# Two windowed attention stages rebuilt in steps of two heads: 128 keys for every 64 queries, 64x64 score tiles, the mask added on TensorE

## The chip, the cores and the metric

The kernel runs on all 8 cores of one Trainium2 chip. Each core works alone on 2 of the 16 batch items with its own copy of the weights; nothing is exchanged. The metric is the device time of the slowest core in microseconds (us). Each core has TensorE (PE, with its weight loads as PEld), VectorE (DVE), ScalarE (ACT), GpSimd (POOL), and DMA queues that SyncE (SP) starts.

## What is computed

Six sublayers in a row, each on the normalised running x (256 tokens by 128 per item): a mixture of 8 experts (F0), attention A0, F0 again, a mixture of 64 small experts (F1), attention A1, F1 again. The change concerns A0 (16 heads of 64) and A1 (16 heads of 8, 4 key/value groups shared by 4 heads each, biases on q, k, v and the output). Both see only the last 64 keys. The reference of A0; A1's differs in what was just named, with `CONTEXT_LEN` = 64 as its window:

```python
        b, s, _ = x.shape
        qkv = jnp.einsum('bsd,de->bse', x, Wqkv)
...
        scale = DH ** (-0.5)
        scores = jnp.einsum('bhsd,bhtd->bhst', q, k) * scale
        i = jnp.arange(s)[:, None]
        j = jnp.arange(s)[None, :]
        mask = (j >= i - WIN + 1) & (j <= i)
        mask_value = -jnp.finfo(scores.dtype).max
        scores = jnp.where(mask[None, None], scores, mask_value)
        attn = jax.nn.softmax(scores, axis=-1)
        out = jnp.einsum('bhst,bhtd->bhsd', attn, v)
        out = out.transpose(0, 2, 1, 3).reshape(b, s, H * DH)
        return jnp.einsum('bse,ed->bsd', out, Wout)
...
    x = x + 0.5 * _L0_ffn_ref(_layernorm(x, axis=-1), L0_ffn_router_w, L0_ffn_w_fc, L0_ffn_w_proj, L0_ffn_shared_fc, L0_ffn_shared_proj)
    x = x + _L0_attn_ref(_layernorm(x, axis=-1), L0_attn_Wqkv, L0_attn_Wout)
```

## The kernel before

One program per core, written engine by engine, with semaphores. `PHASES = F0, A0, F0, F1, A1, F1`; each phase does items `it` 0 and 1 one after the other. Nothing reorders: each engine runs its list in the order in which the Python loops write it, and a wait holds up everything behind it on that engine.

An attention item walks over 16 heads `u`, one step each, `attention_item` of every engine. For a head of 256 queries in two tiles of 128 (tile 0 sees keys 0 to 127, tile 1 sees keys 64 to 255, so 192 of them):

- PE `scores_of` (L1583, L1585) writes the scores of two heads to banks 0 and 1, in row tiles of 64 (A0, plain fp32) or 32 (A1, where DVE rounds q and k into fp32r parts). A plain fp32 product has two records of each kind in the trace, an fp32r product one.
- DVE `mask_of` (L1162) adds the mask, scales, and takes the maximum, one operation and one read of the accumulator per tile, into `masked` in SBUF.
- ACT `exp_of` (L826) makes `probs` and sums from `masked`, two operations a head, each with a read of the accumulator.
- DVE `rsum_of` (L1176) two heads later; POOL `norm_of` (L666) scales `probs`.
- PE `turn_p` (L1594), `TURN_LAG` = 4 heads later, transposes three blocks of 128 keys (the block between the two tiles' own keys is kept zero on the outer side); DVE or ACT (`PT_ACT`) copies them to `pt` (L1172, L815).
- PE `pv_of_two` (L1617, L1619), 6 heads later, makes the outputs of two heads in two column tiles, banks 4 and 5 in turn; ACT `o_out` (L867) copies a full bank to `ot`, and `y_part` (L1560) projects.

Between these, the table `jobs` places the projections QK and V of this item or the next (`job_pe`, L1259 to L1261, banks 6 and 7); ACT (`job_act`, L839, L846, L856, L858) copies them out. In A1, POOL (`parts_of`, L658) and DVE (`qk_of`, L1182) then split q and k. Six QK/V jobs of A0's first item (`prelude`) stand among the last products of the F0 phase ahead. In the last steps of item 1 the next phase's normalisation (`xn`, L942, L1266), routing and first products are laid in. The copy of the last F phase's accumulator (`acc_out`, ACT) and its transposition (`turn_acc`, L1322) stand in the first steps.

Of the kernel before, what the change touches and what calls it, by code (L numbers as in the profile page):

```python
# [21 lines left out]
P = 128  # L22
# [109 lines left out]
class Attention:  # L132
# [5 lines left out]
    def __init__(self, kind, heads_a_chunk, dh, y_steps, y_step, xt_step, jobs, early=(), add_step=0):  # L138
# [3 lines left out]
        self.group = 2 * heads_a_chunk  # L142
# [6 lines left out]
    def at_step(self, it, u):  # L149

        return [(name, i, it + offset) for step, name, i, offset in self.jobs if step == u and it + offset < BATCHES]
# [4 lines left out]

    def order(self):

        jobs = [(name, i, 0) for name, i in self.prelude]
        for it in range(BATCHES):  # L160
            for u in range(HEADS):
                if it == 0 and u == self.xt_step:
                    jobs.append(("XT", 0, 1))
                jobs += self.at_step(it, u)
                if it == 1 and u == self.y_step:
                    jobs.append(("Y", 0, 0))
        return jobs + [("XT", 0, 2), ("Y", 0, 1)]

    def banks(self):

        placed, had = {}, {}
        for n, job in enumerate(self.order()):
            bank = 6 + n % 2
            if n < len(self.early) or job == ("XT", 0, 2):
                bank = 6
            if job == ("Y", 0, 1):
                bank = LAST_Y
            placed[job] = bank, had.get(bank)
            had[bank] = job
        return placed  # L180


A0 = Attention("A0", 2, DH0, 3, 9, 5, [
    (0, "QK", 4, 0), (1, "QK", 5, 0), (2, "QK", 6, 0), (3, "QK", 7, 0), (7, "V", 2, 0), (8, "V", 3, 0),
    (9, "QK", 0, 1), (10, "QK", 1, 1), (12, "QK", 2, 1), (13, "QK", 3, 1), (14, "V", 0, 1), (15, "V", 1, 1)])
A1 = Attention("A1", 4, DH1, 2, 10, 6, [
    (0, "QK", 2, 0), (3, "QK", 3, 0), (8, "QK", 0, 1), (9, "V", 0, 1), (12, "QK", 1, 1), (15, "V", 1, 1)],
    early=(10, 12, 13, 14), add_step=2)
# [17 lines left out]
A_STATS, A_RSTD, A_XN, A_XT, A_ROUTE = 13, 13, 15, 16, 17  # L206
A_UPS = {"A0": (18, 20), "A1": (18, 20, 21)}
A_ACTS = (20, 22)


GATE_ACT = {("F0", "F0"): 12, ("F0", "F1"): 12, ("F1", "F1"): 11, ("A0", "F0"): 18, ("A1", "F1"): 17}
GATE_SQRT = {("F0", "F0"): 13, ("A0", "F0"): 20}
# [6 lines left out]
}  # L219

PT_ACT = {"A0": ((), (13, 14, 15)), "A1": ((2, 5, 8, 11, 14), (2, 5, 8, 11, 13, 14, 15))}

# [5 lines left out]
def late(u, lag, ph, it):  # L228

    h = u - lag  # L230
    if 0 <= h < HEADS:
        return it, h
    if h < 0 and it:
        return it - 1, h + HEADS
    return None


def steps(it):

    return range(HEADS + (O_LAG if it == BATCHES - 1 else 0))  # L240

# [8 lines left out]
def build(nc, x_in, w0_in, router_in, wqkv_in, wout_in, w1_in, bias1_in, const_in, sel_in,  # L250
          wa1_in, bqk1_in, wo1_in, brow1_in, out):
    with ExitStack() as ctx:
# [39 lines left out]
        consts = place("consts", [P, P + 320 + E0], F32)  # L292
        ident, mask, iota8 = consts[:, 0:P], consts[:, P:P + 320], consts[:, P + 320:P + 320 + E0]
        ident_b = place("ident_b", [P, P], BF16)
# [50 lines left out]
        pt0 = place("pt0", [P, 4, 384], F32, region_d())  # L345
# [59 lines left out]
        probs_zeroed = sem("probs_zeroed")  # L405
# [33 lines left out]
        heads = dict(A0=HEADS, A1=HEADS)  # L439
        scores = Signal(sem("scores"), **heads)  # L440
# [1316 lines left out]
```

## Time and profile before

| | |
|---|---|
| runs of the kernel | 426.16 us median of 3 (425.01 to 437.82) |
| the profiled execution | 424.17 us; span of its slowest core (7) 422.2 us |
| spans of the 8 cores | 417.9 to 422.2 us |
| granted TensorE clock, mean | 0.963 to 0.980 |
| busy share of the span | PE 86%, PEld 76%, DVE 71%, ACT 67%, POOL 56% |
| A0, first scores to last output product | 94.8 to 157.3 us |
| A1, the same | 298.7 to 353.8 us |

The engines' busy shares overlap. A PE record is counted from its start to its modelled end, so records of one stream overlap; what one product costs is read from start to start.

### The profile page before, as it was taken

What the parts mean: (1) busy time and instruction counts of PE and PEld (TensorE: products, weight loads), DVE (VectorE), ACT (ScalarE), POOL (GpSimd) and SP (SyncE); (2) the same over time, 40 slices, a digit from 0 to 9 for tenths busy, and PEclk for the clock granted to TensorE, in tenths of its full rate; (3) what the DMA queues carried; (4) which work ended last, traced back from release to release, by engine and by line L of the source; (5) the groups of instructions that cost most, each with busy time, mean ns of one, the idle gap of its engine ahead of it and who ended that gap; (6) DMA issues with size and microseconds to landing.
All of it is one profiled execution on the core that took longest, in us unless ns stands there. A gap on an engine that the chain in (4) does not pass through costs nothing.

```text
span 422.2 us, 8610 instructions; the slowest of 8 cores (417.9 to 422.2 us)
## 1 busy us (share of the span) xinstructions
PE 362.4 (86%) x2868; PEld 318.9 (76%) x2868; DVE 298.8 (71%) x882; ACT 284.0 (67%) x671; POOL 235.9 (56%) x351
## 2 busy tenths in 40 slices
PE   1386879999999978896997998999989989898996
PEld 1286868997776757795997987989756657797995
DVE  3678967947646573897699688674768876868753
ACT  1366567758878455883888666766778967676773
POOL 3899799924434346969873064235557751134053
PEclk9999999999999999997898999899969999999999
DMA  7626402100000000222110100000000000000000
GB/s 190 149 87 187 131 2 74 47 31 2 2 2 4 0 2 3 74 77 68 45 57 1 28 1 2 2 0 2 2 2 0 3 2 2 1 2 0 14 2 13
DMA packets 7853, 13.80 MB, mean 33 GB/s; under 512 B 1313, under 2 KB 4130, under 8 KB 7810
## 3 DMA queue, kind: packets, MB, share of 16 engines
q1 hardware_dynamic: 7810, 13.26, 11.4%
q8 instruction: 23, 0.38, 0.3%
q14 instruction: 20, 0.16, 0.1%
HBM read 12.99 MB, written 0.26 MB: 31 GB/s over the span
## 4 chain that ended last, share of the span: by engine, by line
PE 42%; POOL 20%; DVE 19%; issue 12%; ACT 4%; DMA 1%; SPq 0%; DVEq 0%; POOLq 0%; ACTq 0%
PE bank L1259 9%; PE bank L1260 8%; PE bank L1261 8%; POOL xe L593 7%; POOL hhi L606 7%; PE bank L1594 4%; DVE hlo L1085 3%; DVE h_f L1133 3%; PE bank L1617 3%; PE bank L1465 2%; POOL w0hi L572 2%; PE bank L1583 2%; DVE xn L942 2%; PE bank L1560 2%; DVE masked L1162 2%
## 5 line engine op out<-in xcount | busy, mean ns | idle before, releaser
L728 ACT ACTIVATE r_f<-bank 128x512 f32<-128x512 f32 (+1 forms) x140 | 82.2, 587 | 29.6 <-PE bank L1261 28.0
L1085 DVE TENSOR_TENSOR hlo<-h_f,hhi 128x512 fp32r<-128x512 f32 (+1 forms) x108 | 84.3, 794 | 13.0 <-POOL hhi L606 10.9
L666 POOL TENSOR_SCALAR probs<-probs,rsums 128x128 f32<-128x128 f32 (+1 forms) x128 | 51.1, 412 | 44.1 <-DVE rsums L1176 43.8
L609 POOL TENSOR_TENSOR hlo<-h_f,hhi 128x512 fp32r<-128x512 f32 x32 | 42.1, 1320 | 50.4 <-ACT hhi L744 50.4
L1133 DVE TENSOR_TENSOR h_f<-bank,r_f 128x512 f32<-128x512 f32 x64 | 43.9, 689 | 34.8 <-PE bank L1465 31.8
L826 ACT ACTIVATE probs<-masked,negmax 128x128 f32<-128x128 f32 (+1 forms) x128 | 53.5, 421 | 19.1 <-DVE negmax L1162 18.6
L744 ACT ACTIVATE hhi<-h_f 128x512 fp32r<-128x512 f32 (+1 forms) x68 | 42.0, 618 | 34.8 <-DVE h_f L1133 33.9
L606 POOL TENSOR_SCALAR hhi<-h_f 128x512 fp32r<-128x512 f32 x72 | 54.4, 762 | 14.6 <-ACT h_f L736 14.4
L1162 DVE CUSTOM_DVE_ANT_0 masked<-bank,consts 128x128 f32<-128x128 f32 (+1 forms) x128 | 36.0, 319 | 34.6 <-PE bank L1585 34.1
L736 ACT ACTIVATE h_f<-r_f 128x512 f32<-128x512 f32 x72 | 45.4, 632 | 5.5 <-DVE hlo L1085 3.9
L593 POOL TENSOR_SCALAR xe<-xn,gate 128x128 f32<-128x128 f32 x64 | 45.1, 715 | 2.1 <-DVE gate L1015 2.1
L1259 PE MATMUL bank<-xehi,w0hi 128*128 128x256 f32 x128 | 38.8, 303 | 7.8 <-DVE xelo L1078 5.3
L1259 PE MATMUL bank<-hhi,w0hi 128*128 128x256 f32 x144 | 43.0, 299 | 0.6 <-ACT acc_sb L693 0.6
L1259 PE MATMUL bank<-hhi,w1hi 128*128 128x256 f32 x132 | 42.1, 319 | 0.8 <-ACT acc_sb L693 0.8
L1260 PE MATMUL bank<-hlo,w0hi 128*128 128x256 f32 x144 | 41.2, 286 | 0.0
L1259 PE MATMUL bank<-xthi,w1hi 128*128 128x256 f32 x132 | 39.3, 298 | 2.1 <-DVE w1lo L917 2.1
L1261 PE MATMUL bank<-hhi,w0lo 128*128 128x256 f32 x144 | 41.1, 286 | 0.0
L1260 PE MATMUL bank<-xtlo,w1hi 128*128 128x256 f32 x132 | 38.0, 288 | 0.0
L1261 PE MATMUL bank<-xthi,w1lo 128*128 128x256 f32 x132 | 37.8, 286 | 0.0
L577 POOL TENSOR_TENSOR rstd<-var,nhalf 128x2 f32<-128x2 f32 x12 | 9.5, 792 | 50.5 <-DVE var L937 50.5
L1260 PE MATMUL bank<-hlo,w1hi 128*128 128x256 f32 x132 | 36.8, 279 | 0.0
L1261 PE MATMUL bank<-hhi,w1lo 128*128 128x256 f32 x132 | 36.8, 279 | 0.0
(162 smaller groups left out, 1072.2 us busy)
## 6 DMA issues: line engine op xcount, KB each, us to landing
stage<-in_w SPq DMA_DIRECT2D x23, 384.0 KB, 3.2
stage<-in_wqkv SPq DMA_DIRECT2D x4, 384.0 KB, 3.7
wout<-in_wout SPq DMA_DIRECT2D x1, 512.0 KB, 5.1
sel<-in_sel SPq DMA_DIRECT2D x1, 384.0 KB, 6.3
stage<-in_wa SPq DMA_DIRECT2D x1, 384.0 KB, 3.2
x<-in_x SPq DMA_DIRECT2D x2, 128.0 KB, 5.0
wo<-in_wo SPq DMA_DIRECT2D x1, 256.0 KB
out<-x SPq DMA_DIRECT2D x2, 128.0 KB, 2.2
```

Source lines behind the costliest of these rows:

```text
L593: ins = nc.gpsimd.tensor_scalar(xe[:, q % 2, e, j, :], xn[:, it, j, :], gate[:, it, j, 2 * q + e:2 * q + e + 1], 1.0, ALU.mult, ALU.mult)
L606: nc.gpsimd.tensor_scalar(hi, h, 1.0, 1.0, ALU.mult, ALU.mult).then_inc(hi_made.by(g), 1)
L666: ins = nc.gpsimd.tensor_scalar(p, p, rsums[:, u % PR, t:t + 1], 1.0, ALU.mult, ALU.mult)
L728: nc.scalar.activation(r_f[:, g % RR, 0:n], bank[g % UPB][:, 0:n], func).then_inc(act_made.by(g), 1)
L736: nc.scalar.activation(h_f[:, g % HR, :], r_f[:, g % RR, :], ACT.Square).then_inc(h_made.by(g), 1)
L826: ins = nc.scalar.activation(dst, src, ACT.Exp, bias=negmax[:, u % PR, t:t + 1], scale=-1.0, accum_out=sums[:, u % PR, t:t + 1])
L1085: nc.vector.tensor_tensor(hlo[:, g % RING, 0:n], h_f[:, g % HR, 0:n], hhi[:, g % RING, 0:n].bitcast(F32), ALU.subtract).then_inc(lo_made.b ...
L1133: ins = nc.vector.tensor_tensor(h, bank[gate_bank(ph, it, c)][:], r, ALU.mult)
L1162: ins = nc.vector.tensor_tensor_reduce(out=MASKEDS[a.kind][:, u % MASKED_BUFS, cols], in0=bank[u % 2][:, cols], in1=mask[:, cols], scale=- ...
L1259: nc.tensor.matmul(o, whi, vhi, start=start, stop=False)
L1260: nc.tensor.matmul(o, whi, vlo, start=False, stop=False)
L1261: return nc.tensor.matmul(o, wlo, vhi, start=False, stop=stop)
```

## The change

A step `s` now takes a pair of heads `p`, 8 steps an item. Every block of 64 queries sees exactly 128 keys: queries 0 to 127 keys 0 to 127; queries 128 to 191 keys 64 to 191; queries 192 to 255 keys 128 to 255. So a head has 2 x 128 columns of scores, not 128 + 192.

```diff
-SUM_LAG = 2
-TURN_LAG = 4
-PV_LAG = 6
-O_LAG = 7
-MASKED_BUFS = 4
-EARLY_HEADS = 2
-PR = 8
+SUM_LAG = 1
+TURN_LAG = 3
+DRAIN = 3
+PR = 4
+PTR = 2
...
-A0 = Attention("A0", 2, DH0, 3, 9, 5, [
...
+A0 = Attention("A0", 2, DH0, 3, 3, 3, 0, [
+    (0, "QK", 2, 0), (1, "QK", 3, 0), (2, "QK", 4, 0), (3, "QK", 5, 0), (3, "V", 2, 0), (4, "QK", 6, 0),
+    (5, "QK", 7, 0), (5, "V", 3, 0), (6, "QK", 0, 1), (6, "QK", 1, 1), (7, "V", 0, 1), (7, "V", 1, 1)])
...
+        TURNED, SUMMED = 4, 5
...
+            def scores_of(ph, a, it, p):
...
+                if exp_done.past(ph, it, p - 1):
+                    pe.wait_ge(exp_done.sem, exp_done.at(ph, it, p - 1))
+                o = two[p % 2]
+                for h in range(2):
+                    nc.tensor.matmul(o[:, h, 0:256], ident_b, mask_b, start=True, stop=False)
+                for t in range(2):
+                    for h in range(2):
...
+                        for b in range(2):
+                            first = 64 * (b + 1) * t
+                            mm = nc.tensor.matmul(o[64 * b:64 * b + 64, h, P * t:P * t + P],
+                                                  q[:, P * t + 64 * b:P * t + 64 * b + 64], k[:, first:first + P],
+                                                  start=False, stop=(t == 1))
+                mm.then_inc(scores.sem, 1)
...
-                for t in range(BT):
-                    cols = slice(0, 128) if t == 0 else slice(128, 320)
-                    ins = nc.vector.tensor_tensor_reduce(
...
+                cols = two[p % 2][:, :, 0:256].rearrange("p h (t k) -> p h t k", t=2)
+                nc.vector.tensor_reduce(negmax[:, p % PR, :].rearrange("p (h t) -> p h t", h=2), cols, AX_X, ALU.max,
+                                        negate=True).then_inc(max_ready.sem, 1)
...
+                nc.gpsimd.tensor_tensor(probs, probs, rsums[:, p % PR, :].unsqueeze(2).broadcast_to([P, 4, P]),
+                                        ALU.mult).then_inc(p_ready.sem, 1)
...
+            def mid_of(ph, it, half, to, of):
+
+                sp.wait_ge(v_ready.sem, v_ready.at(ph, it, 2 * half + 2))
+                landed = mid_at(ph, it, half)[0]
+                sp.dma_start(to[0:64, :], of[64:128, 0, :]).then_inc(landed, 16)
+                sp.dma_start(to[64:128, :], of[0:64, 1, :]).then_inc(landed, 16)
...
-                for c in range(3):
...
+                for j in range(4):
+                    mm = nc.tensor.transpose(bank[TURNED][:, j * P:(j + 1) * P], PROBS[PHASES[ph]][:, p % PR, j, :], ident)
```

The rest of it, in words:

- The mask is a bf16 product of an identity with a mask of two 128-column halves, one per head, ahead of the score products, which add to it. `masked` is gone; ACT's `exp_of` reads the scores in PSUM, 4 operations of 128 columns a step. The scale goes into A0's q weights (`Q_PIECES`) and A1's q copy. The score banks are pairs (`two0`, `two1`); `scores_of(p)` waits for the exponentials of pair p - 2.
- A1 takes q and k in plain fp32 with 8 rows a head; `parts_of`, `qk_of`, and their tiles are gone. V's bias is added in the copy, no longer by a product (L1545).
- Every copy of a QK or V job moves from ACT to DVE (`job_dve`, up to two a step). All `pt` copies are on DVE, one of 512 columns a pair. POOL scales a pair in one operation of 512 columns.
- The transposed blocks have one bank (4), the outputs one bank (5): `pv_of` of the first pair of a chunk group waits for the copy `o_out` of the group before.
- `pv_of` has three parts of 128, 64 and 64 queries; the middle one takes `mid0` or `mid1`, values of keys 64 to 191, which two DMAs on SP assemble from `v` (halves of A0's v: 64 partitions x 2 KB each). SP's queue holds these waits behind the first four pieces of F1's weights.
- `prelude` of A0 has four jobs, not six; two QK jobs move into the stage. A1's first `max_of` stands ahead of the last `lo_of` of F1, its first `scores_of` ahead of the last product; `turn_acc` stands in A1's step 1, and the ACT copy ahead of it behind the first pair's exponentials.
- A0's weights come in 6 pieces of 512 columns, not 4 of 768. The constants shrink from 456 to 136 columns.

On TensorE, in the middle of A0's first item, this is what one round over two heads was (the names are tiles; `consts` holds the identity, `xthi`, `xtlo` the input's parts):

```order
L1583 MATMUL bank<-qk_98 128x128 x2
L1585 MATMUL bank<-qk_98 128x192 x2
L1594 MATMUL bank<-consts,probs_106 128x128 x3
L1259 MATMUL bank<-xthi,wqkv_hi 128x256
L1260 MATMUL bank<-xtlo,wqkv_hi 128x256
L1261 MATMUL bank<-xthi,wqkv_lo 128x256
L1259 MATMUL bank<-xthi,wqkv_hi 128x256
L1260 MATMUL bank<-xtlo,wqkv_hi 128x256
L1261 MATMUL bank<-xthi,wqkv_lo 128x256
L1594 MATMUL bank<-consts,probs_106 128x128 x3
L1617 MATMUL bank<-pt_99,v_104 64x256 x2
L1619 MATMUL bank<-pt_99,v_104 64x128 x2
```

At the same place in the changed kernel, one step, where L1545 is the mask, L1556 the scores, L1567 the transposes and L1595 the outputs:

```order
L1567 MATMUL bank<-consts,probs_107 128x128 x4
L1236 MATMUL bank<-xthi,wqkv_hi 128x256
L1237 MATMUL bank<-xtlo,wqkv_hi 128x256
L1238 MATMUL bank<-xthi,wqkv_lo 128x256
L1236 MATMUL bank<-xthi,wqkv_hi 128x256
L1237 MATMUL bank<-xtlo,wqkv_hi 128x256
L1238 MATMUL bank<-xthi,wqkv_lo 128x256
L1545 MATMUL two<-consts_b 128x256 x2
L1556 MATMUL two<-qk_98 64x128 x8
L1595 MATMUL bank<-pt_99,v_104 64x128 x2
L1595 MATMUL bank<-pt_99,mid_105 64x64 x2
L1595 MATMUL bank<-pt_99,v_104 64x64 x2
```

Six transposes became four, four score products became two mask products and eight of half the width, four output products became six.

On VectorE one head of A0 had these rows before:

```order
L1162 ISA masked_107,negmax<-bank,consts 128x128
L1162 ISA negmax 128x1
L1162 ISA masked_107,negmax<-bank,consts 128x192
L1162 ISA negmax 128x1
L1176 RECIPROCAL rsums<-sums 128x2
L1172 COPY pt_99<-bank 128x384
```

A step of two heads with two jobs (step 5) has these now:

```order
L1121 COPY pt_99<-bank 128x512
L1139 COPY qk_98<-bank 128x512
L1156 COPY v_104<-bank 128x512
L1113 TENSOR_REDUCE negmax<-two 128x4
L1128 RECIPROCAL rsums<-sums 128x4
```

The maximum now stands behind the step's job copies, which ScalarE made before.

## Rows read from the trace of the kernel before

**Rows 1.** Busy time by window: start:end, length, PE, PEld, DVE, ACT, POOL (records), clock, DMA, GB/s.

```profile
94.80:157.30 62.50, 59.55 (x497) 44.67 (x496) 40.08 (x226) 43.93 (x161) 27.04 (x67) 1.00 0.01 2
298.70:353.80 55.10, 49.57 (x388) 34.75 (x386) 42.31 (x225) 44.80 (x166) 31.66 (x73) 0.94 0.01 1
```

**Rows 2.** Busy time by window, columns as in Rows 1: A1's start, and the stretch behind.

```profile
299.00:309.00 10.00, 7.17 (x51) 5.41 (x50) 8.05 (x42) 8.26 (x30) 5.06 (x11) 0.97 0.00 1
309.00:317.00 8.00, 7.96 (x47) 5.67 (x48) 4.47 (x25) 5.40 (x22) 4.03 (x9) 0.61 0.01 2
```

**Rows 3.** Timeline of PE, A0, two heads: start us, length, engine, line, operation, records.

```profile
109.95 0.49 PE L1583 MATMUL bank<-qk 64*128 64x128 f32 x4
110.28 0.49 PE L1585 MATMUL bank<-qk 64*128 64x192 f32 x4
110.70 0.55 PE L1594 MATMUL bank<-consts,probs 128*128 128x128 f32 x3
111.01 0.36 PE L1259 MATMUL bank<-xthi,wqkv_hi 128*128 128x256 f32 x1
...
111.80 0.49 PE L1594 MATMUL bank<-consts,probs 128*128 128x128 f32 x3
112.23 0.65 PE L1617 MATMUL bank<-pt,v 128*64 128x256 f32 x4
112.71 0.39 PE L1619 MATMUL bank<-pt,v 128*64 128x128 f32 x4
113.03 0.49 PE L1583 MATMUL bank<-qk 64*128 64x128 f32 x4
```

**Rows 4.** Timeline of PE, A1, two heads.

```profile
330.06 0.33 PE L1583 MATMUL bank<-qk 32*128 32x128 f32 x2
...
330.46 0.88 PE L1594 MATMUL bank<-consts,probs 128*128 128x128 f32 x6
331.26 0.63 PE L1617 MATMUL bank<-pt,v 128*32 128x256 f32 x4
331.72 0.39 PE L1619 MATMUL bank<-pt,v 128*32 128x128 f32 x4
```

**Rows 5.** Timeline of PE in F1: two bf16 products of 256 columns.

```profile
282.35 0.39 PE L1465 MATMUL bank<-cwt,sel 96*128 96x256 bf16 x2
...
282.70 0.28 PE L1260 MATMUL bank<-hlo,w1hi 128*128 128x256 f32 x1
```

**Rows 6.** Timeline of the weight loads (PEld) at Rows 3's output products.

```profile
112.22 0.20 PEld L1617 LDWEIGHTS bank<-pt,v 128*64 128x64 f32 x4 [0.17 <-issue]
```

**Rows 7.** Groups by line and shape: count, busy us, mean ns, idle before and releaser.

```profile
L1133 DVE TENSOR_TENSOR h_f<-bank,r_f 128x512 f32<-128x512 f32 x64 | 43.9, 689 | 34.8 <-PE bank L1465 31.8 <-ACT r_f L728 3.0
L1038 DVE TENSOR_REDUCE e_a<-bank 128x128 f32<-128x256 f32 x4 | 1.7, 416 | 0.8 <-PE bank L1288 0.8
L609 POOL TENSOR_TENSOR hlo<-h_f,hhi 128x512 fp32r<-128x512 f32 x32 | 42.1, 1320 | 50.4 <-ACT hhi L744 50.4
```

**Rows 8.** Timeline of ACT in A0: the two exponentials of one head.

```profile
111.42 0.40 ACT L826 ACTIVATE probs<-masked,negmax 128x128 f32<-128x128 f32 x1 [0.76 <-DVE negmax L1162]
...
111.82 0.44 ACT L826 ACTIVATE probs<-masked,negmax 128x192 f32<-128x192 f32 x1
```

**Rows 9.** Timeline, start of A1: table load, then TensorE's longest wait there.

```profile
299.95 1.28 ACT L826 ACT_TABLE_LOAD   x1 [0.96 <-DVE negmax L1162]
...
307.61 0.33 PE L1583 MATMUL bank<-qk 32*128 32x128 f32 x2 [1.62 <-DVE negmax L1162]
```

**Rows 10.** Timeline of PE at the end of A0: last scores, then a wait.

```profile
146.99 0.49 PE L1583 MATMUL bank<-qk 64*128 64x128 f32 x4 [0.49 <-DVE negmax L1162]
...
151.39 0.41 PE L1266 MATMUL bank<-consts,xn 128*128 128x128 f32 x2 [1.06 <-DVE xn L942]
```

**Rows 11.** The page's DMA issues: count, KB each, median us from issue to landing.

```profile
x<-in_x SPq DMA_DIRECT2D x2, 128.0 KB, 5.0
```

More of the change, by code:

```diff
@@ L160, in order @@
         for it in range(BATCHES):
-            for u in range(HEADS):
-                if it == 0 and u == self.xt_step:
+            for s in range(STEPS):
+                if it == 0 and s == self.xt_step:
                     jobs.append(("XT", 0, 1))
-                jobs += self.at_step(it, u)
-                if it == 1 and u == self.y_step:
-                    jobs.append(("Y", 0, 0))
+                now = self.at_step(it, s)
+                if it == 1 and s == self.y_step:
+                    now = now[:1] + [("Y", 0, 0)] + now[1:]
+                jobs += now
         return jobs + [("XT", 0, 2), ("Y", 0, 1)]
     def banks(self):
-        placed, had = {}, {}
-        for n, job in enumerate(self.order()):
+        placed, had, n = {}, {}, 0
+        for job in self.order():
             bank = 6 + n % 2
-            if n < len(self.early) or job == ("XT", 0, 2):
+            n += 1
+            if len(placed) < len(self.early) or job == ("XT", 0, 2):
                 bank = 6
-            if job == ("Y", 0, 1):
-                bank = LAST_Y
+            if job[0] == "Y":
+                bank = 7 if job[2] == 0 else LAST_Y
+            if ("Y", 0, 0) in placed and job[0] != "Y":
+                bank = 6
             placed[job] = bank, had.get(bank)
@@ L763, in tail @@
                     if not a.early:
[L764 to L767 removed]
+                        acc_out(ph, it)
             def pieces_hi(ph, it, step):
@@ L1109, in tail @@
                     x_add(ph, it, TAIL)
+                elif not is_ffn(nxt) and not ATTENTION[PHASES[nxt[0]]].early:
+                    for name, i in ATTENTION[PHASES[nxt[0]]].prelude:
+                        job_dve(nxt[0], ATTENTION[PHASES[nxt[0]]], 0, name, i)
             def f0_item(ph, it):
@@ new lines, in attention_item @@
+                    for name, i, item in jobs[:1]:
+                        job_pe(ph, a, item, name, i)
+                    if it and 0 <= s - a.y_step < a.y_steps:
+                        y_part(ph, a, it - 1, s - a.y_step)
+                    for name, i, item in jobs[1:]:
+                        job_pe(ph, a, item, name, i)
+                    if it:
+                        for c, when in enumerate(A_UPS[a.kind]):
+                            if s == when:
+                                if c == 0:
+                                    pe.wait_ge(xt_lo.sem, xt_lo.at(ph + 1, 0, 1))
+                                    pe.wait_ge(exp_done.sem, exp_done.at(ph, it, STEPS))
+                                up_of_tokens(ph + 1, 0, c)
@@ L1742 @@
         "wa1": wa1, "bqk1": bqk1, "wo1": wo.reshape(HEADS * 32, D), "brow1": brow1,
+        "bv1": bv.reshape(P),
     }
```

565 lines of the change are left out of this document (253 added, 312 removed), and 4 rows, old and new, of the table GATE_DVE.

## The prediction, made before the changed kernel had run

> **What bounds the kernel now.** I read busy time by window first. In A0's 62.50 us TensorE is busy for 59.55, VectorE for 40.08, ScalarE for 43.93, GpSimd for 27.04 [rows 1]: A0 is bound by TensorE. A1 is less clear: TensorE 49.57 of 55.10, ScalarE 44.80, VectorE 42.31 [rows 1]. Its TensorE time is swollen: from 309 to 317 us the granted clock is 0.61 [rows 2], so 8.0 x 0.39 = 3.1 us of work were lost between the two levels, 2.4 and 1.2 GHz, right after a start in which TensorE was busy for only 7.17 of 10 us. I then read TensorE's timeline start to start, since lengths of records overlap. Two neighbouring heads cost in A0: scores 109.95 to 110.70 = 0.75; transposes 110.70 to 111.01 and 111.80 to 112.23 = 0.74; outputs 112.23 to 113.03 = 0.80; together 2.29 us [rows 3]. In A1: 330.06 to 330.46 = 0.40; 330.46 to 331.26 = 0.80; outputs by A0's figure 0.80; together 2.00 [rows 4]. There are 16 such pairs in each stage, 36.6 and 32 us.
>
> The rows show how packed tiles behave. The four records of 128 columns in the score group (two heads, two records each) take 0.33 us [rows 3]. Output products of 256 columns take 0.48 us for four records, of 128 columns 0.32 with the change of tiling behind them [rows 3]. So two tiles run side by side: a round of 128 columns costs about 0.11, of 256 about 0.21 (0.48 less an entry of 0.05, halved), and of 192 about 0.16. The score group is then 2 x 0.11 + 2 x 0.16 = 0.54 of streaming, and 0.75 - 0.54 = 0.21 for entering and leaving its tiling.
>
> **TensorE, part by part.** Scores: eight products, four tiles for each half of the queries, two records each. If all four tiles run side by side that is 4 rounds of 0.11 and 0.21 for the tiling, 0.65. No row has four tiles at once; the nearest are two row tiles and two column tiles, each concurrent [rows 3]. The other bound is one column tile after the other, 4 rounds more, 0.65 + 0.44 = 1.09. I take 0.65, since neither direction of packing costs anything in the rows. The mask: two bf16 products of 256 columns. Two such and one fp32r product take 282.35 to 282.70 = 0.35 [rows 5]; less 0.11 for the third leaves 0.24. Transposes: four for six, 0.74 x 4/6 = 0.49. Outputs: the 256-column rounds (2 x 0.21) become two of 128 (0.11) in whole and four of 64 columns at about 0.055: 0.80 - 0.42 - 0.22 + 0.22 + 0.22 = 0.60. A 64-column round could be held up by its weight load, but four loads finish within 0.20 us [rows 6]. Sum 0.65 + 0.24 + 0.49 + 0.60 = 1.98. **A0 saves 0.31 x 16 = 5.0 us. A1, which had fp32r scores, saves 0.02 x 16 = 0.3 us.** The two QK jobs that leave A0's prelude (6 fp32r products each) only move from one full stretch of TensorE into another: zero.
>
> **The other engines per step.** ScalarE: one exponential of 128 columns with its accumulator read takes 111.42 to 111.82 = 0.40 [rows 8], four 1.6; every second step in A0 has an output copy besides, by VectorE's figure for such a pass at most 0.69 [rows 7]. That is 2.0 on average, no more than a TensorE step without a job; with a QK job (0.7) TensorE's is 2.7. Reading PSUM in place of SBUF I cost at nothing. VectorE: the maximum over 512 columns has no row. Below, 256 columns reduce in 0.416; above, twice that, 0.83; the plain two-operand pass over 512 PSUM columns is 0.689, and I take 0.69 [rows 7]. The `pt` copy of 512 columns I put at the same 0.69. With up to two job copies of 0.69 and a reciprocal a step costs 1.6 to 3.0: hidden behind TensorE, though the maximum now waits behind the copies. Without that cover a late maximum would be paid in full, 0.7 for each job copy, in about 20 steps. GpSimd: one two-operand pass over 512 columns, 1.32 [rows 7], hidden, but at the ends on the path.
>
> **Waits.** A step is coarser. After a pair's scores come maximum 0.7, exponentials 1.6, reciprocal 0.2, scaling 1.3, then the transposes: 3.8 us. A lag of three steps gives that room in the middle (outputs 0.6 and two whole steps of at least 2.0 lie between), not at the start. In A0 the first `turn_p` and the `xn` ahead of it come late: +0.6. Bank 5 is alone: an output group waits for the copy of the last one. The copy starts behind the exponentials of its step, 0.7 + 1.6 after the step's scores, and ends 0.6 later, at 2.9; the next group begins 2.0 after the scores in a step without a job, 2.7 or more with one. I take one short step in A0, one in A1, 0.9 each. A wait that goes: at A0's end TensorE waits 1.06 for `xn` [rows 10], whose statistics now stand two steps ahead; A1's end is written alike. From last scores to last outputs it was 157.3 - 147.0 = 10.3 us [rows 1, 10], six heads behind; now the tails of three pairs (1.1 each), routing and `xn` (0.8), first products (1.4) and a part of the 3.8 us that they don't cover make about 7.3. Of these 3.0 us 1.3 are already counted in the cheaper rounds; 1.7 remain, and the same in A1.
>
> A1's start: TensorE now waits for the last `lo_of` behind the first maximum (0.7 + 0.7), then for `acc_out` behind a table load of 1.28 [rows 9] and four exponentials (1.6). Scores are done two pairs later than before by about 1.8 us; against it goes most of the 1.62 wait [rows 9], since POOL and DVE no longer split q and k: +0.8 net. The clock loss of 3.1 us I leave as it is. In A0 half a microsecond of short waits in its middle goes with the fewer handovers.
>
> SP's queue: the `mid` DMAs pass only piece loads whose buffers free later. The tightest one follows V's last copy in step 5 of item 1; behind that copy stand scores and outputs of step 5 (1.5), step 6 (2.0) and step 7 up to its outputs (1.4), 4.9 us. The slowest issue of 128 KB took 5.0 at the crowded start [rows 11], and the queue is idle here, so I cost it at zero, at most 2 us in four places. The smaller constants and A1's work taken from F1's end: -0.5.
>
> **Sum.** A0: -5.0 + 0.6 + 0.9 - 1.7 - 0.5 = -5.7. A1: -0.3 + 0.9 - 1.7 + 0.8 = -0.3. Elsewhere -0.5. Together -6.5. Walking both stages step by step with the same figures gives more for A0's middle, since steps with long jobs hide waits that a sum counts: -8. I take -7, against the execution that gave the durations, 424.2 us, of which 422.2 are span. That is 417; it lay 2.0 below the median of the runs shown and 0.8 below their fastest, so I stay at 417.5.
>
> **Rivals.** *Column tiles one after the other.* The two 64-query blocks of a head share their rows of the array. Each step then has 4 rounds more: 0.44 x 32 = 14.1, and 417.5 + 14 = 431.5, slower than before. It decides from a score group of 0.65 + 0.23 on, where the gain of 7 is gone. Against it: output products share all rows between two column tiles and still run paired [rows 3]. *Weight loads in turn.* If loads onto the same rows cannot overlap, each of the 4 rounds waits one load of 0.05 (0.20 for four [rows 6]) more: 0.2 x 32 = 6.4, so 424, no change. The Trainium skill, "TensorE: Matmul & The Clock Gate", Part 3, "The mechanism", has loads overlapping running products only where the row group differs, which speaks for this rival. By that rule the time would be this 424. Against it stands that four loads onto the same rows, for two column tiles, end within 0.20 us and their products run paired [rows 3, 6]. *Coarse steps leave waits.* If the maximum behind the copies and the 3.8 us chain cost 0.3 a step more, 32 x 0.3 = 9.6: 427. For it: the waits in A1's start; against: TensorE is busy for 109.1 of the 117.6 us of both stages [rows 1]. *More than forecast.* If A1's start keeps TensorE busy enough that no half clock follows (3.1) and bank 5 never waits (1.8), with the walk's 1: 411.6.
>
> **Numbers.** Forecast (411 to 422.5) 0.52; more than forecast 0.13; loads in turn 0.08; coarse waits 0.14; column tiles in turn 0.13. The range leaves out a tenth at each end: 408 to 430. About 2% is what a measurement of this kernel can tell from no change, 417.6 on the fast side and 434.7 on the slow one. Faster by over 2%: half of the first (0.27) and the second, 0.40. Slower by over 2%: the upper part of column tiles and of coarse waits, 0.13. Within 2%: 0.47.
>
> **What would show it.** Score groups of 0.65 us and mask pairs of 0.24, start to start; A0's window near 57 us with the two jobs in it, A1's near 55; ScalarE's exponentials 1.6 a step without long waits for `negmax`; waits of L1595 for `ot`; the clock behind A1's start. Wrong if score groups are above 0.85, if a step in the middle of A0 is not 2.0 plus its jobs, if `negmax` heads ScalarE's waits and TensorE waits for exponentials, or if `mid` is waited for.

## The result, and the profile after

| | before | after |
|---|---|---|
| median of the runs shown | 425.59 us (4 runs, 423.82 to 437.82) | 435.77 us (4 runs, 435.03 to 441.43) |
| ratio after to before | | 1.028, 95% interval 1.017 to 1.040 |
| the profiled execution | 424.17 us, span 422.2 | 435.03 us, span 433.2 (core 7) |
| granted TensorE clock, mean | 0.963 to 0.980 | 0.932 to 0.948 |

The changed kernel is slower by about 10 us. The interval lies above 1 but includes 1.02, so a loss of more than 2% is likely and not certain. The forecast was 417.5 with a range to 430. Some executions of any kernel are slower on one die at a lower clock; medians and spreads here include them, ratios leave them out.

Busy time by window of the changed kernel: A0, A1, the time between, the time behind (columns as in [rows 1]).

```profile
94.70:161.00 66.30, 59.53 (x702) 48.56 (x700) 44.25 (x105) 29.45 (x140) 19.05 (x19) 0.90 0.07 17
302.70:365.00 62.30, 54.95 (x631) 42.78 (x631) 38.67 (x101) 29.74 (x138) 18.04 (x18) 0.78 0.01 3
161.00:302.70 141.70, 124.55 (x996) 118.58 (x992) 106.09 (x214) 98.39 (x171) 80.33 (x96) 0.96 0.09 28
365.00:433.20 68.20, 58.83 (x495) 54.82 (x491) 42.47 (x81) 42.87 (x76) 21.25 (x17) 1.00 0.02 5
```

Against [rows 1] A0 grew by 3.8 us and A1 by 7.2; the rest did not. TensorE is busy for the same 59.5 us in A0 although its program is shorter, and the clock beside it is 0.90, not 1.00. In A1 it is 0.78, not 0.94. ScalarE has 29 us of work where it had 44.

PE's timeline in A0, one step with its jobs around it (columns as in [rows 3]):

```profile
128.22 0.39 PE L1545 MATMUL two<-consts_b 128*128 128x256 bf16 x2
128.54 0.67 PE L1556 MATMUL two<-qk 64*64 64x128 f32 x16
129.14 0.44 PE L1595 MATMUL bank<-pt,v 128*64 128x128 f32 x4
129.41 0.28 PE L1595 MATMUL bank<-pt,mid 128*64 128x64 f32 x4
129.52 0.29 PE L1595 MATMUL bank<-pt,v 128*64 128x64 f32 x4
129.74 0.66 PE L1567 MATMUL bank<-consts,probs 128*128 128x128 f32 x4
130.15 0.36 PE L1236 MATMUL bank<-xthi,wqkv_hi 128*128 128x256 f32 x1
```

Start to start: masks 0.32 with the change of tiling, eight score products (sixteen records) 0.60, outputs 0.60, transposes 0.41; together 1.93 us where 1.98 was forecast. At full clock a step costs what was forecast.

So where is the time? I cut each stage into three stretches by the starts of product groups in PE's timeline: the *start*, from the first scores to those of the fifth pair; the *middle*, to the last pair's scores; the *drain*, to the last output group. Starts of score products are meant, the masks ahead of them count as the stretch before. In brackets stands the work lost to the lower clock: 1 less the granted clock, times the length of the stretch.

| us (lost) | A0 start | middle | drain | A1 start | middle | drain |
|---|---|---|---|---|---|---|
| before, core 7 | 11.1 (0) | 41.0 (0) | 9.5 (0) | 12.9 (1.6) | 32.1 (1.8) | 9.2 (0) |
| after, core 7 | 14.8 (1.7) | 37.4 (0) | 13.3 (5.1) | 15.6 (5.7) | 32.2 (2.8) | 13.9 (4.9) |
| after, core 2 | 13.2 (0) | 37.4 (0) | 9.7 (0) | 16.0 (6.2) | 31.8 (2.3) | 13.8 (5.1) |

A0's middle is 3.6 us shorter over 11 steps, 0.33 a step. What was lost was lost at the ends and, in A1, in the part of the middle into which the fall of its start runs: 20 us of work on core 7 against 3.4 before. Core 2 runs the same program, and in A0 its clock held. Windows of core 7, then of core 2:

```profile
150.00:160.00 10.00, 9.22 (x64) 8.24 (x62) 4.26 (x18) 3.00 (x12) 3.02 (x3) 0.51 0.00 1
304.00:308.00 4.00, 2.31 (x15) 2.04 (x15) 1.85 (x5) 1.89 (x9) 0.00 (x0) 0.89 0.00 0
308.00:316.00 8.00, 7.40 (x67) 5.19 (x66) 5.98 (x16) 3.28 (x17) 2.79 (x3) 0.50 0.00 1
316.00:324.00 8.00, 8.00 (x74) 6.10 (x74) 3.81 (x8) 3.01 (x16) 2.08 (x2) 0.50 0.01 2
324.00:328.00 4.00, 4.00 (x69) 3.23 (x61) 2.64 (x7) 1.64 (x9) 1.05 (x2) 0.97 0.02 7
```

```profile
150.00:156.00 6.00, 4.84 (x55) 4.09 (x55) 4.48 (x21) 1.76 (x6) 1.90 (x2) 1.00 0.00 1
```

The kernel before fell to 0.5 in A1's start for about 7 us [rows 2]; the changed one stays at 0.50 (1.2 GHz) for 16 us there, although TensorE is busy for 8.00 of 8.00 us in the second half, and falls in both drains too. Each fall stands behind waits of TensorE. These are the longest in A0, then in A1 (engine, what, line, releaser: us in total, times, longest):

```profile
PE bank L1595 <- ACT ot L819: 2.2, 2, 2.0
PE bank L1236 <- DVE xtlo L897: 1.8, 1, 1.8
PE bank L1530 <- ACT ot L819: 1.0, 1, 1.0
PE bank L1243 <- DVE xn L891: 0.9, 1, 0.9
```

```profile
PE bank L1595 <- DVE pt L1121: 1.9, 2, 1.2
PE bank L1595 <- ACT ot L819: 1.8, 2, 1.6
PE two L1236 <- DVE hlo L1034: 1.4, 1, 1.4
```

The one of 2.0 us, ahead of the outputs of pair 4, is the clearest. VectorE's timeline, then ScalarE's, then PE's:

```profile
145.62 0.41 DVE L1165 TENSOR_TENSOR x<-bank,x 128x256 f32<-128x256 f32 x1
146.06 0.49 DVE L877 BATCH_NORM_STATS2 stats<-x 128x6 f32<-128x128 f32 x2
146.59 0.25 DVE L882 BATCH_NORM_AGGREGATE mv<-stats 128x2 f32<-128x6 f32 x2
146.87 0.17 DVE L886 TENSOR_SCALAR var<-mv 128x2 f32<-128x2 f32 x1
146.95 0.69 DVE L1113 TENSOR_REDUCE negmax<-two 128x4 f32<-128x512 f32 x1
```

```profile
147.67 0.37 ACT L808 ACTIVATE probs<-two,negmax 128x128 f32<-128x128 f32 x1 [1.59 <-DVE negmax L1113]
...
149.06 0.61 ACT L819 ACTIVATE ot<-bank 128x512 f32<-128x512 f32 x1
```

```profile
147.16 0.67 PE L1556 MATMUL two<-qk 64*64 64x128 f32 x16
149.81 0.44 PE L1595 MATMUL bank<-pt,v 128*64 128x128 f32 x4 [1.98 <-ACT ot L819]
```

The addition and six small operations stand ahead of the maximum, four exponentials ahead of the copy, and the one output bank waits for that copy.

Two theories remained. **Clock:** the extra time is work done at 1.2 GHz. **Waits:** the chains through VectorE, ScalarE and GpSimd are longer, and the slow products only lie in their gaps.

### The profile page after: what moved, and what is told of

The parts are those of the page before. It is cut to its first block, busy times and chain, and to the rows that moved or that the text cites. A ratio compares the mean times of both kernels' runs of the same rounds, so it can differ in the third digit from the quotient of the medians.

```text
span 433.2 us, 8969 instructions; the slowest of 8 cores (427.2 to 433.2 us)
## 1 busy us (share of the span) xinstructions
PE 368.5 (85%) x3308; PEld 331.6 (77%) x3308; DVE 301.3 (70%) x640; ACT 250.7 (58%) x612; POOL 210.5 (49%) x247
## 4 chain that ended last, share of the span: by engine, by line
PE 43%; DVE 22%; POOL 16%; issue 11%; ACT 6%; DMA 1%; SPq 0%; DVEq 0%; POOLq 0%; ACTq 0%
POOL xe L613 7%; PE two L1236 7%; PE two L1237 6%; PE two L1238 6%; POOL hhi L626 6%; DVE hlo L1034 4%; PE bank L1595 4%; PE two L1556 4%; PE bank L1567 4%; DVE h_f L1085 3%; PE bank L1436 2%; DVE xn L891 2%; ACT probs L808 2%; PE bank L1530 2%; PE bank L1236 2%
## 5 line engine op out<-in xcount | busy, mean ns | idle before, releaser
L727 ACT ACTIVATE r_f<-two 128x512 f32<-128x512 f32 (+1 forms) x140 | 82.1, 587 | 31.9 <-PE two L1238 30.5
L808 ACT ACTIVATE probs<-two,negmax 128x128 f32<-128x128 f32 x128 | 45.3, 366 | 53.6 <-DVE negmax L1113 53.3
L626 POOL TENSOR_SCALAR hhi<-h_f 128x512 fp32r<-128x512 f32 x72 | 54.3, 760 | 14.9 <-ACT h_f L735 14.8
L1236 PE MATMUL two<-xehi,w0hi 128*128 128x256 f32 x128 | 39.0, 304 | 6.5 <-DVE xelo L1027 5.0
L1236 PE MATMUL two<-hhi,w1hi 128*128 128x256 f32 x132 | 42.1, 319 | 2.2 <-DVE hlo L1034 1.4
L1236 PE MATMUL two<-hhi,w0hi 128*128 128x256 f32 x144 | 43.3, 300 | 0.7 <-ACT acc_sb L692 0.7
L1236 PE MATMUL two<-xthi,w1hi 128*128 128x256 f32 x132 | 39.9, 302 | 2.1 <-DVE w1lo L865 2.1
L1238 PE MATMUL two<-hhi,w0lo 128*128 128x256 f32 x144 | 41.4, 287 | 0.0
L1237 PE MATMUL two<-hlo,w0hi 128*128 128x256 f32 x144 | 41.3, 287 | 0.0
L1237 PE MATMUL two<-xtlo,w1hi 128*128 128x256 f32 x132 | 38.6, 292 | 0.0
L1238 PE MATMUL two<-xthi,w1lo 128*128 128x256 f32 x132 | 38.3, 290 | 0.0
```

The source lines that it names most:

```text
L626: nc.gpsimd.tensor_scalar(hi, h, 1.0, 1.0, ALU.mult, ALU.mult).then_inc(hi_made.by(g), 1)
L727: nc.scalar.activation(r_f[:, g % RR, 0:n], bank[g % UPB][:, 0:n], func).then_inc(act_made.by(g), 1)
L808: ins = nc.scalar.activation(PROBS[PHASES[ph]][:, p % PR, j, :], src, ACT.Exp, bias=negmax[:, p % PR, j:j + 1], accum_out=sums[:, p % PR, ...
L1236: nc.tensor.matmul(o, whi, vhi, start=start, stop=False)
L1237: nc.tensor.matmul(o, whi, vlo, start=False, stop=False)
L1238: return nc.tensor.matmul(o, wlo, vhi, start=False, stop=stop)
```

## The experiments

All start from the changed kernel. The tables give the slowest core of each profiled execution.

**1. Fill the waits.**

```diff
+            def fill(key, b):
+                for _ in range(FILL.get(key, 0)):
+                    nc.tensor.matmul(bank[b][:, 0:256], ident_b, mask_b, start=True, stop=True)
...
+                            pe.wait_ge(x_added.sem, x_added.at(ph, 0, 1))
+                            fill((a.kind, it, s, "pv"), 7)
```

> The changed kernel with products that nobody reads (bf16, 256 columns, 0.11 us each at full clock) put on TensorE at the sixteen places where it stands waiting in the two attention stages, 7 to 18 of them, about as long as each wait. Nothing else moves. Theory C (clock): the extra time is work done at 1.2 GHz; by the windows of the changed kernel 66.3 x 0.10 = 6.6 us were lost so in A0 and 62.3 x 0.22 = 13.7 in A1, before 0 and 3.1. Filled waits keep the clock near 1.00 in both stages, and most of 17 us comes back where TensorE is the bound: 8 to 14 us less than the changed kernel's 435.8, so 422 to 428. Theory W (waits): the ends of the stages are chains over VectorE, ScalarE and GpSimd, whose operations keep their length; the slow products only lie in gaps that were there anyway. Then the clock rises and the time falls by less than 4 us, 432 to 436.

Measured: 429.2 us (4 runs, 428.1 to 430.6), ratio to the kernel before 1.010 [1.009, 1.012].

| us (lost) | A0 start | middle | drain | A1 start | middle | drain |
|---|---|---|---|---|---|---|
| filled, core 2 | 13.2 (0) | 37.4 (0) | 12.5 (0) | 12.0 (0) | 30.3 (0) | 15.9 (3.4) |

6.6 us less, a little short of the range of the clock theory and well past that of the waits. A1's start is 3.6 us shorter with nothing but useless products added. The drains are too long for a reason of their own: A0's took 9.7 us on those cores where the clock held unaided, 12.5 here, so my filling was longer than the waits.

**2. The same with the filling cut to the waits.**

```diff
-        FILL = {..., ('A0', 1, 8, 'pv'): 10, ('A0', 1, 9, 'pv'): 14, ('A0', 1, 10, 'pv'): 14, ...}
+        FILL = {..., ('A0', 1, 8, 'pv'): 7, ..., ('A1', 1, 7, 'pv'): 14, ('A1', 1, 8, 'pv'): 7, ('A1', 1, 9, 'pv'): 5, ...}
```

> As the first filled kernel, the order of the changed kernel untouched, but no filling where its trace showed that it was longer than the wait (A0's last two outputs, A1's y part), and 14 products at A1's outputs of pair 4, where a wait of 1.83 us was left. Theory C: with the clock full everywhere in the stages, A0 takes 13.2 + 37.4 + 9.7 = 60.3 us (start, middle, drain, as on those cores of the changed kernel where the clock was full there) and A1 11.95 + 29.75 + about 10.5 = 52.2, against 65.4 and 61.6 on the slowest core. That is 14 us less than 435.8, 421 to 424, on the level of the kernel before. If theory W holds for what is left, the time stays above 427.

Measured: 422.5 us (11 runs, 421.0 to 429.9), ratio 0.993 [0.991, 0.996]. On every core A0 took 13.2, 37.4, 9.7 and A1 12.0, 30.3, 10.9, with no loss. Windows of core 6, A0 and A1:

```profile
95.20:155.50 60.30, 59.45 (x746) 48.11 (x746) 43.48 (x101) 29.06 (x140) 18.81 (x19) 1.00 0.08 19
299.40:352.70 53.30, 50.07 (x684) 39.29 (x685) 37.51 (x99) 29.62 (x138) 18.05 (x18) 1.00 0.01 3
```

The order of all other work is untouched, every wait has its chain as before, and 13 us are gone. This decides for the clock.

**3. Fill A1's start alone**, three waits.

> Filling in the three waits of A1's start alone (before the last product of F1 13, before the accumulator is turned 5, before xn is turned 8), nothing in A0 or in A1's drain. Theory C: A1's start and middle take 11.95 + 29.75 = 41.7 us on every core, where the changed kernel took 47.7 to 49.3, so 6 to 7 us less, 429 to 430; A0 and both drains keep what they lose. Theory W: less than 2.5 us, since the chain through the maximum, the exponentials and the copy of the accumulator stays.

Measured: 429.7 us (4 runs, 428.8 to 430.9), ratio 1.010 [1.005, 1.015].

| us (lost) | A0 start | middle | drain | A1 start | middle | drain |
|---|---|---|---|---|---|---|
| core 2 | 14.7 (1.7) | 37.4 (0) | 13.3 (5.1) | 12.0 (0) | 30.3 (0) | 13.9 (5.1) |

Nearly half of the effect (6.1 of 13.2 us) comes from 26 small products in three waits of one start, as the clock theory had it.

**4. V2 one step later**, where the second wait (1.8 us for `xtlo`) stood.

```diff
-    (0, "QK", 2, 0), (1, "QK", 3, 0), (2, "QK", 4, 0), (3, "QK", 5, 0), (3, "V", 2, 0), (4, "QK", 6, 0),
+    (0, "QK", 2, 0), (1, "QK", 3, 0), (2, "QK", 4, 0), (3, "QK", 5, 0), (4, "QK", 6, 0), (4, "V", 2, 0),
```

> The one job V2 of A0's first item moves from step 3, where it waits 2.1 us for xtlo in its bank, to step 4. Theory W: the 2.1 us are saved, at most, and TensorE finds other work: 1 to 2 us less, 434. Theory C: the half clock from 106 to 109.7 goes too (1.8 us of work lost), so 3 to 4 us less, 432; nothing changes in A1.

Measured: A0's start is 11.2 us on all eight cores in place of 13.2 or 14.8, and the middle, which now holds V2, is still 37.4. So 2.0 us were wait and 1.5 clock, where the clock had fallen. The whole kernel shows less of it: 435.4 us (4 runs, 432.2 to 438.9), ratio 1.029 [1.023, 1.034]. The metric is the slowest of 8 cores, and which one that is depends on the falls that are left.

**5. Side work behind the maximum** in steps 6 and 7 of item 1.

```diff
-                    if s == stats_at:
-                        stats_of(*nxt, 0)
...
                     if summed and s <= STEPS:
                         rsum_of(ph, *summed)
+                    if it:
+                        if s == a.y_step + a.y_steps:
+                            y_of(ph, a, it - 1)
+                        side(s, nxt, stats_at, xn_at)
```

> In item 1 VectorE's addition of item 0's output, the statistics and xn of the next phase (steps 6 and 7) stand behind the step's maximum and reciprocal, not ahead of them; GpSimd's rstd likewise behind the scaling. The maximum of pair 6 started at 146.95 behind 1.3 us of such work, and pair 6's exponentials hold up the copy of bank 5 for which the outputs at 149.81 waited 2.25 us. Theory W: that stall shrinks by 1.3 us in A0 and as much in A1, and with it most of the two drains: 2 to 3 us less than the changed kernel, 433. Theory C: if the shorter stall keeps the clock up through the drains, 4 to 8 us less, 428 to 432; if the clock still falls, no more than 1.

A miss for both theories: 442.6 us (4 runs, 441.9 to 452.8), ratio 1.043 [1.041, 1.045]. The drains did not shrink (12.2 to 12.4 us in A0 where 3.4 were lost, as with other kernels of the same loss; A1 14.3 against 13.8), since `xn` came later by what the maximum gained. And core 6 spent a whole stretch of A1 at the lower clock:

```profile
306.00:340.00 34.00, 33.31 (x284) 25.51 (x284) 17.80 (x42) 12.80 (x66) 9.03 (x9) 0.51 0.01 4
```

Its A1 middle took 39.5 us for 32. This edit touches nothing ahead of that stretch in A1. One core fell for 34 us, and it alone set the time. The unedited kernel can do the same: in its run of 441.4 us core 2 took 439.6 at a mean clock of 0.918, the others at most 434.7. So what this edit does is read from its drains; it isn't shown that the 442.6 us are its doing.

**6. ScalarE's copy of the accumulator ahead of A1's first exponentials.**

> A1's start: the copy of the accumulator stands ahead of the first pair's exponentials on ScalarE, as it stood ahead of them in the kernel before. It now ends at 306.5; it would end at about 303.5, the exponentials 0.4 later. Theory W: turn_acc, x, statistics, xn and the second pair come 1.5 to 2.5 us sooner: 433.5 to 434.5. Theory C: 16 us of A1 run at 1.2 GHz after this start (clock 0.50 from 308 to 324); with the waits of 1.7 and 1.0 us still there the fall comes all the same, and the gain is 1 to 3 us, unless the stretch ends sooner, when it is up to 8.

No gain: 441.2 us (4 runs, 435.8 to 443.3), none below the changed kernel's median. The copy waits for the last product of F1, which waits for `lo_of` behind the maximum, so it could not come sooner: it starts 3.1 us after A1's first scores, as without the edit. A1's start took 13.4 us on the core with a short fall, as without the edit, and one core again had a middle of 39.5.

**7. Both orders of A1's start as they had been.**

```diff
-                if attention_behind(ph, it):
-                    max_of(ph + 1, 0, 0)
                 lo_of(ph, it, NU1 - 1)
+                if attention_behind(ph, it):
+                    max_of(ph + 1, 0, 0)
```

(and the edit of 6)

> A1's start with both of the orders of the kernel before: VectorE's last lo_of ahead of the first maximum, and ScalarE's copy of the accumulator ahead of the first exponentials. The wait of 1.7 us before the last product of F1 goes, the copy ends at about 304.5 instead of 306.5, and from the first scores of A1 to those of the fifth pair it takes 1.5 to 2.5 us less than the 13.4 us that it takes where the clock is full. Theory W: 1.5 to 2.5 less in all. Theory C: the clock falls in this start on every core so far, for 3.4 to 33 us; if the shorter waits spare it, 6 to 8 us less than the changed kernel, if not 2.

Measured: 432.7 us (4 runs, 431.2 to 432.8), ratio 1.018 [1.013, 1.023], 3 less. A1's start took 12.1 to 13.2 us for 15.4 to 16.0. The clock still fell.

**8. A second output bank in the drain.**

```diff
+        def summed_bank(a, it, k):
+            return 7 if it and 2 * k == a.chunks // 2 else SUMMED
...
-                o, pt = bank[SUMMED], PTS[a.kind]
+                o, pt = bank[summed_bank(a, it, k)], PTS[a.kind]
```

> A second output bank in the drain: in item 1 the outputs of the group that begins with pair 4 go to bank 7, which is free from step 6 on, so they wait neither for the copy of bank 5 nor for the exponentials ahead of it. Theory W: the stalls of 2.25 us (A0) and 1.8 us (A1) before outputs 4 go, but the pt copies and the transposes behind them take part of it back: the drain of A0 takes 11.5 to 12.5 us instead of 13.3, 2 to 3 us less in all. Theory C: 4 to 6 us less if the clock holds in the drains.

A0's drain took 10.1 to 10.3 us (1.7 lost) for 13.3, A1's 11.8 to 12.9. PE's wait for `ot` at the outputs is gone from A0's drain (core 1); what leads is the `pt` copy:

```profile
PE bank L1602 <- DVE pt L1125: 1.3, 2, 0.8
PE bank L1534 <- ACT ot L823: 0.8, 1, 0.8
```

Yet the whole took 435.3 us (4 runs, 432.3 to 437.0), ratio 1.026 [1.020, 1.033]: on cores 0 and 7 A1's middle took 39.5 us, and the gain went there.

**9. No mask products.**

```diff
-                for h in range(2):
-                    nc.tensor.matmul(o[:, h, 0:256], ident_b, mask_b, start=True, stop=False)
```

> The two mask products of every step are left out (so all 128 keys of a block take part). By the forecast's price, 0.24 a step, A0 from the fifth pair's scores to the last pair's (11 steps) takes 37.36 - 2.6 = 34.7 us if TensorE bounds every step there, and 32 steps give 7.7. Theory W (another engine bounds the steps): the same stretch shrinks by less than 1 us.

A0's middle: 35.3 us for 37.4, 2.1 over 11 steps, 0.19 a step for a price of 0.24. The waits of TensorE in that stretch are 1.2 us with the masks and 1.6 without (core 0), which is most of the difference. So TensorE bounds the steps there, but for these waits. And the whole kernel, with 32 pairs of products taken out, took 436.7 us (4 runs, 436.1 to 438.5), no less than with them. Cores 0 to 3:

```profile
core 0: 434.2 us, clock 0.914
core 1: 431.9 us, clock 0.909
core 2: 432.3 us, clock 0.917
core 3: 420.4 us, clock 0.955
```

Where the clock held, the removal is worth 2.3 us in A0 (core 2: 58.0 us for 60.3) and 1.6 in A1's middle (core 3: 28.2 for 29.8). In A1 the changed kernel's cores lost 13 to 15 us of work; seven cores now lost 20 to 26, and gave the saving back. Core 3 lost 6.6, so its 420.4 us shows the removal and a shorter fall together.

**10. The orders together**: 4, 5, 7 and 8.

> The order changes together: V2 in step 4, the side work of steps 6 and 7 behind the maximum, both orders of A1's start as before, and the second output bank in the drains. Their single effects on the stretches, where measured: A0's start 14.75 to 11.2, A0's drain 13.3 to 11.0 and less with the bank. Theory W: 3.5 + 3 + 2 + 1 = 9 to 10 us less than the changed kernel's 435.8, 426. Theory C: with shorter waits the stretches at 1.2 GHz in A0's start and one or both drains go as well, 12 to 16 us less, 420 to 424, below the kernel before.

Measured: 430.1 us (4 runs, 428.8 to 431.3), ratio 1.011 [1.007, 1.016]; short of both. On the slowest core A0's drain took 12.2 (3.4 lost), and A1's 14.3 to 15.0 on all (5.1 to 6.1), longer than with the bank alone. Edit 5 is the one that does harm in the drains: where A0's lost 1.7 us, it took 11.0 with both edits (core 5), 11.0 with edit 5 alone (core 1) and 10.1 with the bank alone.

**11. Orders without edit 5**, and three routing steps of A1 behind the copy of pair 6.

```diff
-    ("A1", "F1"): {8: (1, 2, 3, 4), 9: (5, 6, 7, 8, 9, 10, 11), 10: (12, 13, 14)},
+    ("A1", "F1"): {8: (1,), 9: (2, 3, 4, 5, 6, 7, 8, 9), 10: (10, 11, 12, 13, 14)},
```

> Orders only, no filling: V2 in step 4, both orders of A1's start as before, the second output bank in the drains, and three of A1's routing steps behind the copy of pair 6 in place of ahead of it. The statistics stay where the changed kernel has them. From the runs so far: A0's start 11.2, its drain 10.1, A1's start 12.9, its middle 30 to 32, its drain 11; together 11 to 13 us less than the changed kernel, 423 to 425, the same as the kernel before within 1%.

Measured: 423.5 us (12 runs, 422.8 to 431.1), ratio 0.997 [0.995, 0.999]. The routing steps moved with it, so the 6.6 us to experiment 10 aren't shown to be edit 5's alone.

**12. The same orders, with the waits that are left filled**, 2 to 8 products at a place.

> The orders of the run before and products that nobody reads in the waits that are left, 2 to 8 at a place, none longer than its wait at full clock. Theory C: no half clock in either stage; A0 11.2 + 37.4 + 9.2 = 57.8 us, A1 11.5 + 29.8 + 9.5 = 50.8, 18 us less than the changed kernel: 417 to 419, which is what was forecast, and 1 to 2% below the kernel before. Theory W: the filling gives less than 2 us over the orders alone.

Measured: 416.8 us (5 runs, 415.9 to 417.0), ratio 0.980 [0.977, 0.984]. It is faster than both kernels, than the one before by 1.6 to 2.3%, so whether by more than 2% stays open. Windows of its slowest core, 5, A0 and A1:

```profile
94.50:152.20 57.70, 56.58 (x720) 45.64 (x721) 43.07 (x102) 29.16 (x140) 18.77 (x19) 1.00 0.09 20
296.00:346.70 50.70, 48.42 (x671) 37.80 (x672) 36.45 (x96) 31.02 (x139) 18.04 (x18) 1.00 0.01 4
```

| us (lost) | A0 start | middle | drain | A1 start | middle | drain |
|---|---|---|---|---|---|---|
| 11, core 1 | 11.2 (0) | 37.4 (0) | 11.5 (3.2) | 12.8 (2.5) | 32.0 (2.6) | 9.8 (0) |
| 12, core 5 | 11.2 (0) | 37.4 (0) | 9.0 (0) | 10.5 (0) | 30.3 (0) | 9.8 (0) |

The last 6.8 us are clock again. Of what the filled start of A1 gains, 0.5 us is paid in its middle: that takes 30.3 us in every kernel with a filled start, experiment 3 included, where nothing in the middle is filled, and TensorE waits there 0.5 us for `pt`. Behind a start of 13.4 us it took 29.8 without this wait (experiment 4, core 6).

## Why the prediction was wrong, point by point

**The step that failed** is "The clock loss of 3.1 us I leave as it is." It came out at 20 us of lost work on the slowest core, of which 13.2 sat on the path (435.8 to 422.5 in experiment 2). I had read that a start with TensorE busy for 7.17 of 10 us is followed by half clock [rows 2]. I had also forecast a new wait in A0's start, one for bank 5, and a later A1 start. I priced each wait at its own length and never asked what the clock does behind it. The rows offered a price: one such start had already cost 3.1 us.

**What is left**, 422.5 against 417.5, is 5 us. Experiment 2 has the changed kernel's order at full clock; beside it stands what the prediction's terms make of each stretch of the kernel before (the ends of A0 share what its sum leaves; A1's half clock is kept in, as forecast):

| us | A0 start | middle | drain | A1 start | middle | drain |
|---|---|---|---|---|---|---|
| forecast | 11.5 | 38.0 | 6.5 | 13.7 | 32.7 | 7.5 |
| experiment 2 | 13.2 | 37.4 | 9.7 | 12.0 | 30.3 | 10.9 |

- *A0's start, "+0.6"*: V2 alone waited 2.0 us at full clock (13.2 to 11.2 in experiment 4). I had not followed who uses the bank ahead of V2: `xtlo`, which VectorE makes from ScalarE's `xthi`, and that stands behind the step's four exponentials. VectorE itself stood idle for it:

```profile
103.94 0.42 DVE L897 TENSOR_TENSOR xtlo<-bank,xthi 128x256 fp32r<-128x256 f32 x1 [1.19 <-ACT xthi L684]
```

- *The drains, "about 7.3 us"*: that figure runs to the end of the last outputs, as the 10.3 before it; to their start it is 6.5. Measured were 9.7 in A0 and 10.9 in A1 at full clock, 3.2 and 3.4 over. The gain of 1.7 each did not come. The wait for bank 5, which I had put in the middle at 0.9, stood here, at 2.0 and 1.6 us at the longest; in A0's middle it is 0.2, and TensorE waits another 1.0 for an output copy ahead of item 0's projection. `xn`, `pt` and the copies take turns on VectorE, and exponentials and `ot` on ScalarE; each wait of PE is one of them.
- Against these, A0's middle was 0.6 better than forecast. A1's start and middle were 1.7 and 2.4 better, for the most part because the filling took away the half clock, which cost the kernel before 3.4 us of work there. So the stages make 3.6 of the 5 us; the rest lies outside them, where experiment 2 took 307.3 us on its slowest core, the kernel before 306.3, and 0.5 less was forecast. Why stays open.

**What held.** Score group 0.65 forecast, 0.60 measured; mask 0.24, by experiment 9 0.19 with 0.4 us of new waits in it; outputs 0.60, 0.60. A0's saving of 0.31 a step: 0.33. The maximum 0.69 and the `pt` copy 0.69: both 0.69. The job copies on VectorE are hidden in the middle: but for 1.2 us of waits for `ot` it is TensorE's own work, and it shrinks with that work (experiment 9). Four exponentials take 1.4 us, not 1.6, from PSUM; the scaling of 512 columns 1.04, not 1.32. Groups in A0 (columns as in [rows 7]):

```profile
L808 ACT ACTIVATE probs<-two,negmax 128x128 f32<-128x128 f32 x64 | 22.6, 366 | 28.0 <-DVE negmax L1113 27.9
L666 POOL TENSOR_TENSOR probs<-probs,rsums 128x512 f32<-128x512 f32 x16 | 16.7, 1041 | 36.5 <-DVE rsums L1128 36.5
L1113 DVE TENSOR_REDUCE negmax<-two 128x4 f32<-128x512 f32 x16 | 11.0, 689 | 5.1 <-PE two L1556 5.1
L1121 DVE COPY pt<-bank 128x512 f32<-128x512 f32 x16 | 11.0, 687 | 9.2 <-PE bank L1567 9.2
```

`negmax` does head ScalarE's waits (27.9 us in A0), which I had named, together with TensorE waiting for exponentials, as a sign against me. By itself it is none: ScalarE has 29 us to do in 66. The second half came at second hand: the waits for `ot` and `xtlo` stand behind exponentials. The `mid` transfers took 2.3 us, and nothing waits for them.

**The rivals.** *Column tiles in turn*: the eight score products would have taken 1.09 us; they take 0.60. *Weight loads in turn*: no round shows an added load, the group is 0.60 and not 0.85. The Trainium skill, "TensorE: Matmul & The Clock Gate", Part 3, "The mechanism", has loads overlap running products only where the row group differs; here loads and products for two column tiles in the same rows run beside each other at full rate, and the trace is what decides. *Coarse steps leave waits*, 427: right in kind, wrong in place and price. It spread 0.3 us over 32 steps, by the maximum behind the copies. In A0's middle TensorE waits 1.2 us in all, for output copies; the starts and drains have the rest, and most of their price is the clock. *More than forecast* had named the loss of clock, as something that might vanish. Its opposite, that the loss grows with each new wait, was missing from my list, and the range ended at 430 for that.

**Left open:** why the same wait drops the clock on some cores and not on others (A0's drain: the wait of 2.0 us is there on all eight, the fall on five), and why A1's fall ended at 324 us on most cores and at 340 on one or two in four other kernels (experiments 5, 6, 8, 9). Nor was it tried how much of the kernel before would be won by filling its own A1 start.

## What to carry to other kernels

A wait on TensorE costs its length and, where the clock falls behind it, the work of the next 3 to 34 us at half speed. So cut the stage into start, middle and drain, and read the granted clock of each on every core before pricing an edit. Coarser steps save products in the middle and lengthen the chain at both ends; count the ends first, and keep TensorE fed there, with other work or with products that nobody reads, none longer than the wait. Where the slowest of eight cores is the metric, judge an order by its stretches, not by the median: a real gain of 2 us (experiments 4, 8) hid behind a fall elsewhere.

## What the runs showed of the hardware

- The clock did not return while TensorE was busy all the time: 34 us at 0.51 with PE busy for 33.31 (experiment 5). The stretch was full of products of A1's tiles of 8 rows, all of them done at half speed. The kernel before has such a fall only over about 7 us [rows 2].
- Work taken away can cost as much as it saves: without the masks the clock of seven cores was 0.897 to 0.917, and the time was the same.
- Four tiles of 64 x 64 ran at once, sixteen records of products of 128 columns in 0.60 us, both column tiles of a row tile included; two at a time they would have taken eight rounds of 0.11, 0.88 us.
- Two passes that make `xn` on VectorE took 1.29 us where GpSimd scaled at the same time, and 0.32 us is the shortest single one. VectorE's row, then GpSimd's, then the line's durations (min/median/max in ns):

```profile
99.60 1.29 DVE L891 TENSOR_SCALAR xn<-x,mv,rstd 128x128 f32<-128x128 f32 x2
```

```profile
99.76 1.05 POOL L666 TENSOR_TENSOR probs<-probs,rsums 128x512 f32<-128x512 f32 x1 [0.56 <-DVE rsums L1128]
```

```profile
L891 DVE TENSOR_SCALAR xn<-x,mv,rstd x24: 317/432/1328, 5.7 to 380.1; 128x128 f32<-128x128 f32 x24
```

The second of the two passes took 1.06 of these 1.29 us and ended just behind GpSimd's. The Trainium skill, "GPSIMD Engine Reference", section "1. Specifications", has GpSimd share its SBUF interfaces with VectorE, for VectorE's instructions in a 2-port performance mode or with two SBUF inputs. The trace agrees that there is contention; it doesn't show the mode of this pass. A maximum over PSUM beside such a pass of GpSimd took its usual 0.69 us (the one at 146.95). Without the 0.7 us lost so, most of the wait of 0.9 us for `xn` in A0's start would be gone.
